# A decoder's second stage in one program block, with expert products in split parts

## The diff under test

The second stage becomes one program block, and tiles of the rounds and of the experts share SBUF. Eight of the sixteen zero fills are issued before the rounds, the other eight as soon as the experts' row counts are known. POOL scatters a block one round later, behind the power of the next block's row norm; the denominators are added by DVE instead of POOL. The statistics of the next block stand ahead of the router's work on DVE. Each expert product of f32 operands becomes three products of parts, high by high, high by low and low by high, of type float32r. The parts of the gate-up weights are made in the rounds (ACT copies, DVE subtracts), those of the down weights at their end (ACT and POOL), those of rows and activations in each tile (ACT copies, DVE subtracts). The PE reads the expert's number after the gate-up product of the tile before. Stores trail loads by seven tiles instead of four.

```diff
...
-        wgu, wd = sb("wgu", [P, E, DC, I2]), sb("wd", [P, E, DC, D])
+        wgu, wd_low = sb("wgu", [P, 2, E, DC, I2], F32R), sb("wd_low", [P, E, DC, D], F32R)
...
+        with ExitStack() as rounds:
+            def own(name, shape, dt=F32):
+                return rounds.enter_context(nc.sbuf_tensor("m_" + name, shape, dt))
+
+            ctx_t = [own(f"ctx_t{k}", [P, BT, D]) for k in range(2)]
...
+        with ExitStack() as tiles:
+            def own(name, shape, dt=F32):
+                return tiles.enter_context(nc.sbuf_tensor("m_" + name, shape, dt))
+
+            def own_some(n, name, shape, dt=F32):
+                return [own(f"{name}{i}", shape, dt) for i in range(n)]
+
+            wd_high, hs = own("wd_high", [P, E, DC, D], F32R), own_some(4, "hs", [P, D])
+            hT = own_some(2, "hT", [P, 2, DC, P], F32R)
+            gp, th, ur, ac = (own_some(2, n, [P, D]) for n in ("gp", "th", "ur", "ac"))
+            aT, ys = own_some(2, "aT", [P, 2, DC, P], F32R), own_some(2, "ys", [P, D])
+            past = [v[:].rearrange("p s t -> p (s t)")[:, 0:SLOT_TILES * E].rearrange("p (n e) -> p n e", e=E) for v in (eh, ev)]
+            mine = fk[:].rearrange("p s t -> p (s t)")[:, 0:2 * TILES * E].rearrange("p (n e) -> p n e", e=E)
+            full = fv[:].rearrange("p s t -> p (s t)")[:, 0:E * TILES].rearrange("p (e n) -> p e n", e=E)
+            TV, TK, TF, TY = (tiles.enter_context(nc.psum_tensor("m_" + n, [P, DC, BLK], F32)) for n in ("TV", "TK", "TF", "TY"))
             Yt = TY[:].rearrange("p c (j d) -> p (c j) d", d=D)
+            HT, GU, AT, YB = ([bank[:, k, :] for k in range(2)] for bank in (TV, TK, TF, TY))
+            N = SLOT_TILES
+            LOADS, STORES, LAG = 4, 2, 7
...
-                sp.dma_start(wgu[:], w_gu).then_inc(S("experts_in"), 16)
-                sp.dma_start(wd[:], w_down).then_inc(S("experts_in"), 16)
+                sp.dma_start(wgu[:, 1].bitcast(F32), w_gu).then_inc(S("experts_in"), 16)
+                sp.dma_start(wd_low[:].bitcast(F32), w_down).then_inc(S("experts_in"), 16)
...
+                sp.wait_ge(S("const"), 14)
+                for e in range(E):
+                    sp.dma_start(rows[E * ROOM + e * P:E * ROOM + (e + 1) * P, :], zeros[:]).then_inc(S("filled"), 16)
...
+                sp.wait_ge(S("table"), 1)
+                for e in range(E):
+                    end = sp.value_load(ends[0:1, e:e + 1], min_val=0, max_val=E * ROOM - P)
+                    sp.dma_start(rows[bass.ds(end, P), :], zeros[:]).then_inc(S("filled"), 16)
...
+                for i in range(N + LAG):
+                    if i < N:
+                        load(i)
+                    if i >= LAG:
+                        store(i - LAG)
...
-                def sums(b):
-                    pool.wait_ge(S("fk"), b + 1)
-                    pool.wait_ge(S("qscan"), b + 1)
+                def numerator(b):
                     pool.wait_ge(S("fv"), b + 1)
-                    nc.gpsimd.tensor_tensor(out=den[:], in0=fk[:], in1=qp[:, :, 0:SEQ], op=ALU.add).then_inc(S("den"), 1)
...
+                power(0, 0)
                 for f, y, r in STEPS:
-                    if f is not None:
-                        power(0, f)
                     if r is not None:
                         power(1, r)
                     if y is not None:
-                        sums(y)
+                        numerator(y)
                     if f is not None:
                         weighted(f)
                     if y is not None:
                         quotient(y)
-                    if r is not None:
-                        scatter(r)
+                    if f is not None and f + 1 < BLOCKS:
+                        power(0, f + 1)
+                    if r:
+                        scatter(r - 1)
+                scatter(BLOCKS - 1)
+
+                for n in range(4):
+                    experts = slice(n * E // 4, (n + 1) * E // 4)
+                    pool.wait_ge(S("wd_high"), n + 1)
+                    nc.gpsimd.tensor_tensor(out=wd_low[:, experts], in0=wd_low[:, experts].bitcast(F32), in1=wd_high[:, experts].bitcast(F32),
+                                            op=ALU.subtract).then_inc(S("wd_low"), 1)
...
+                PARTS = ((0, 0), (0, 1), (1, 0))
...
+                def gate_up(i, e):
+                    pe.wait_ge(S("x_hTl"), i + 1)
+                    if i >= 2:
+                        pe.wait_ge(S("x_gp"), i - 1)
+                        pe.wait_ge(S("x_ur"), i - 1)
+                    nc.tensor.matmul(GU[i % 2], ones3[:], bgu[:, e, :].rearrange("q e c -> q (e c)"), start=True, stop=False)
+                    for c in range(DC):
+                        for k, m in PARTS:
+                            last = nc.tensor.matmul(GU[i % 2], hT[i % 2][:, k, c, :], wgu[:, m, e, c, :].rearrange("p e c -> p (e c)"), start=False,
+                                                    stop=c == DC - 1 and (k, m) == PARTS[-1])
+                    last.then_inc(S("x_gu"), 1)
...
+                def down(i, e):
+                    if i == 0:
+                        pe.wait_ge(S("wd_low"), 4)
+                    pe.wait_ge(S("x_aTl"), i + 1)
+                    if i >= 2:
+                        pe.wait_ge(S("x_y"), i - 1)
+                    nc.tensor.matmul(YB[i % 2][:, 0:D], ones3[:], bdn[:, e, :].rearrange("q e c -> q (e c)"), start=True, stop=False)
+                    for c in range(DC):
+                        for k, m in PARTS:
+                            last = nc.tensor.matmul(YB[i % 2][:, 0:D], aT[i % 2][:, k, c, :], (wd_high, wd_low)[m][:, e, c, :].rearrange("p e c -> p (e c)"),
+                                                    start=False, stop=c == DC - 1 and (k, m) == PARTS[-1])
+                    last.then_inc(S("x_dn"), 1)
...
+                expert = {0: chosen(0)}
+                for i in range(-3, N):
+                    if i + 3 < N:
+                        rows_T(i + 3)
+                    if 0 <= i + 2 < N:
+                        gate_up(i + 2, expert[i + 2])
+                        if i + 3 < N:
+                            expert[i + 3] = chosen(i + 3)
+                    if 0 <= i + 1 < N:
+                        act_T(i + 1)
+                    if i >= 0:
+                        down(i, expert.pop(i))
...
+                def weights_high(e):
+
+                    act.wait_ge(S("experts_in"), 32)
+                    nc.scalar.activation(wgu[:, 0, e], wgu[:, 1, e].bitcast(F32), ACT.Copy).then_inc(S("w_high"), 1)
...
+                        weights_high(r)
...
+                for n, (read, count) in enumerate((("vT", BLOCKS), ("vT", BLOCKS), ("fT", BLOCKS), ("kvp", BT * BLOCKS))):
+                    act.wait_ge(S(read), count)
+                    if n == 3:
+                        act.wait_ge(S("fv"), BLOCKS)
+                        act.wait_ge(S("ev"), BLOCKS)
+                    experts = slice(n * E // 4, (n + 1) * E // 4)
+                    nc.scalar.activation(wd_high[:, experts], wd_low[:, experts].bitcast(F32), ACT.Copy).then_inc(S("wd_high"), 1)
...
+                    dve.wait_ge(S("qscan"), b + 1)
+                    dve.wait_ge(S("fk"), b + 1)
+                    nc.vector.tensor_tensor(out=den[:], in0=fk[:], in1=qp[:, :, 0:SEQ], op=ALU.add).then_inc(S("den"), 1)
...
+                def weights_low(e):
+                    dve.wait_ge(S("w_high"), e + 1)
+                    nc.vector.tensor_tensor(out=wgu[:, 1, e], in0=wgu[:, 1, e].bitcast(F32), in1=wgu[:, 0, e].bitcast(F32),
+                                            op=ALU.subtract).then_inc(S("w_low"), 1)
...
+                statistics(0, 0)
                 for f, y, r in STEPS:
-                    if f is not None:
-                        statistics(0, f)
                     if r is not None:
                         residual(r)
                         statistics(1, r)
                     if y is not None:
                         scans(y)
                         reciprocal(y)
+                    if r:
+                        weights_low(r - 1)
+                    if f is not None and f + 1 < BLOCKS:
+                        statistics(0, f + 1)
                     if r is not None:
                         choose(r)
                         place(r)
                 tile_table()
...
-        with ExitStack() as two:
-            HT, GU, AT, YB = ([two.enter_context(nc.psum_tensor(f"m_{n}{i}", [P, BLK], F32)) for i in range(2)] for n in ("HT", "GU", "AT", "YB"))
-            block = two.enter_context(nc.Block())
...
-                for i in range(N + LOADS):
-                    if i < N:
-                        load(i)
-                    if i >= LOADS:
-                        store(i - LOADS)
...
-                    if i + 3 < N:
-                        rows_T(i + 3)
-                    if 0 <= i + 2 < N:
```

(120 more changed lines are left out.)

152 lines of the change are left out of this document (27 added, 125 removed).

## The program it belongs to

```python
def _layernorm(x, axis=-1, eps=1e-05):
    m = jnp.mean(x, axis=axis, keepdims=True)
    v = jnp.var(x, axis=axis, keepdims=True)
    return (x - m) / jnp.sqrt(v + eps)

# x is (64, 64, 256): 4096 rows; stage 2 is the second and third of six lines
x = x + _L0_attn_ref(_layernorm(x), ...)
x = x + _L0_xattn_ref(64, 64, 256, w, u, _layernorm(x), ctx_2048)
x = x + _L0_ffn_ref(_layernorm(x), ...)
x = x + _L1_attn_ref(_layernorm(x), ...)
x = x + _L1_xattn_ref(_layernorm(x), ctx_2048, ctx_2048, ...)
x = x + _L1_ffn_ref(_layernorm(x), ...)

# _L0_xattn_ref: one step along the 64 positions
no = jnp.maximum(o, u + kt); A = jnp.exp(o - no); E = jnp.exp(u + kt - no)
y = (A * p + E * vt) / (A * q + E)
no2 = jnp.maximum(w + o, kt); A2 = jnp.exp(w + o - no2); E2 = jnp.exp(kt - no2)
p, q, o = A2 * p + E2 * vt, A2 * q + E2, no2

# _L0_ffn_ref: 8 experts, the best two of each row, widths 256 -> 512 -> 256
logits = h @ router_weight.T + router_bias
top_vals, top_idx = jax.lax.top_k(logits, TOP_K)
top_w = jax.nn.softmax(top_vals, axis=-1)
gate_up = jnp.einsum('th,ehj->etj', h, gate_up_proj) + gate_up_proj_bias[:, None, :]
gate = jnp.minimum(gate_up[..., ::2], LIMIT)
up = jnp.clip(gate_up[..., 1::2], -LIMIT, LIMIT)
act = (up + 1.0) * gate * jax.nn.sigmoid(gate * ALPHA)
expert_out = jnp.einsum('eti,eih->eth', act, down_proj) + down_proj_bias[:, None, :]
out = jnp.einsum('te,eth->th', scores, expert_out)
```

## The kernel as it stood

| | before |
|---|---|
| time, median of 3 runs | 3397.26 us (3390.83 to 3399.89) |
| time of the profiled execution | 3393.23 us, span 3391.5 us |
| granted PE clock, mean | 0.94 |
| busy, whole span | PE 86%, DVE 76%, POOL 63%, ACT 55% |
| router of the first and the last of 8 rounds (first m_lg) | 1616.4 us, 1833.5 us: 31.0 us a round |
| DVE reciprocal of the denominators, one a round | 6.55 us |
| scatter, 8 issues a round | 0.96 us each, 1.27 us apart |
| last scatter issued, first row load issued | 1847.51 us, 1869.54 us |
| expert tiles, first and last output copy (m_ys, 72) | 1885.5 us, 2180.0 us: 4.15 us a tile |
| PE idle just before the tiles' gate-up bias | 12.4 us in all, 0.17 us a tile |
| DVE in an expert tile | four operations of 0.42 to 0.43 us |

### One profiled run, no edit

One profiled execution on the slowest core, in us unless ns is written; L12 is line 12 of the kernel. 1 busy time (PEld: TensorE's weight loads), 2 busy tenths in 40 slices (PEclk: granted clock), 3 DMA queues, 4 the chain that ended last, 5 costly groups with the idle time before them and its releaser, 6 DMA issues. The chain is left out here.

```text
span 3391.5 us, 67589 instructions
## 1 busy us (share of the span) xinstructions
PE 2902.9 (86%) x21544; PEld 2283.8 (67%) x21576; DVE 2573.7 (76%) x5629; ACT 1870.9 (55%) x4009; POOL 2139.2 (63%) x2622
## 2 busy tenths in 40 slices
PE   6788999999999999997772899657788888888878
PEld 3667888888888888884442444335666666666667
DVE  6667888888888888884564333258999999999983
ACT  5667878787777878873330233234444444444432
POOL 5666666666666666664774000149989898989881
PEclk8989999999999999998885999867999999999999
DMA  4345444444444434433211212300000000000000
GB/s 135 131 140 165 134 146 138 141 135 146 132 142 135 150 126 149 138 104 139 81 69 59 64 63 64 120 20 16 18 20 22 20 21 20 21 20 21 14 9 10
DMA packets 178638, 287.98 MB, mean 85 GB/s; under 512 B 42255, under 2 KB 103832, under 8 KB 177707
## 3 DMA queue, kind: packets, MB, share of 16 engines
q1 hardware_dynamic: 172206, 267.46, 24.6%
q0 software_dynamic: 6144, 16.79, 1.5%
HBM read 221.99 MB, written 53.78 MB: 81 GB/s over the span
## 5 line engine op out<-in xcount | busy, mean ns | idle before, releaser
L1657 POOL TENSOR_TENSOR l_prod<-l_sco,l_kv 128x256 f32<-128x256 f32 x512 | 442.0, 904 | 83.7 <-DVE l_sco L2160 83.7
L717 DVE SCALAR_TENSOR_TENSOR a_cq<-a_PQ,a_taps,a_cq 128x504 f32<-128x504 f32 (+2 forms) x384 | 281.9, 734 | 129.7 <-ACT a_cq L583 120.6
L1650 POOL TENSOR_TENSOR l_prod<-l_q,l_kv 128x256 f32<-128x256 f32 x512 | 363.8, 748 | 10.5 <-DVE l_att L2168 7.6
L717 DVE SCALAR_TENSOR_TENSOR a_ck<-a_PK,a_taps,a_ck 128x504 f32<-128x504 f32 (+2 forms) x384 | 280.8, 731 | 10.3 <-ACT a_ck L583 1.1
L341 POOL TENSOR_TENSOR a_tq<-a_cq,a_tq 128x512 f32<-128x512 f32 x128 | 166.0, 1297 | 154.3 <-ACT a_tq L589 154.3
L411 PE MATMUL a_PQ<-a_x_hi,a_wqk 128*128 (+1 forms) x512 | 203.2, 438 | 51.7 <-POOL a_wqk L292 39.4
L328 POOL TENSOR_TENSOR a_hrs<-a_hve,a_neghalf 128x8 f32<-128x8 f32 x128 | 209.7, 1638 | 22.9 <-DVE a_hve L734 22.9
L484 PE MATMUL a_Y<-a_wo,a_og_parts 128*128 128x256 f32 x1536 | 206.3, 284 | 11.7 <-POOL a_og_parts L335 11.7
L1612 POOL MEMSET l_neghalf<- 128x2 f32 x1 | 0.1, 100 | 335.1 <-POOLq L2247 335.1
L411 PEld LDWEIGHTS a_X<-a_wv,a_xb 128*128 128x128 f32 x1536 | 199.9, 188 | 12.1 <-issue 1.1
L411 PE MATMUL a_X<-a_wv,a_xb 128*128 128x256 f32 x1536 | 204.1, 282 | 0.7 <-DMA a_xb<-a_x_lo 0.7
(11 more groups left out here) (392 smaller groups left out, 8545.1 us busy)
## 6 DMA issues: line engine op xcount, KB each, us to landing
a_wqk<-qk_parts SPq DMA_DIRECT2D x112, 512.0 KB, 3.3
a_wv<-v_parts SPq DMA_DIRECT2D x56, 512.0 KB, 3.8
a_wg<-g_parts SPq DMA_DIRECT2D x112, 256.0 KB, 3.3
a_wo<-o_parts SPq DMA_DIRECT2D x112, 256.0 KB, 2.9
a_dr<-decays SPq DMA_DIRECT2D x256, 64.0 KB, 2.6
m_hs<-sorted_rows SPq DMA_DIRECT2D x72, 128.0 KB, 2.0
sorted_outs<-m_ys SPq DMA_DIRECT2D x72, 128.0 KB, 1.7
qk_parts<-a_wqk SPq DMA_DIRECT2D x16, 512.0 KB, 3.1
```

Source lines behind the costliest of these rows:

```text
L717: nc.vector.scalar_tensor_tensor(out=acc, in0=src, scalar=taps[p][:, tap + k:tap + k + 1], in1=acc, op0=ALU.mult, op1=ALU.add).then_inc(s_ ...
L1650: nc.gpsimd.tensor_tensor(out=prod[:, h], in0=qv[:, h:h + 1, :].to_broadcast([P, H, HD]), in1=kk, op=ALU.mult).then_inc(S("E_pqk"), 1)
L1657: nc.gpsimd.tensor_tensor(out=prod[:, h], in0=sco[:, h:h + 1, :].to_broadcast([P, HD, H]), in1=vv, op=ALU.mult).then_inc(S("E_pav"), 1)
```

## Measured

Run time went down by 2.3%.

| | before | after |
|---|---|---|
| time, median of 4 runs | 3394.05 us (3388.6 to 3399.89) | 3316.22 us (3310.46 to 3320.89) |
| ratio after to before | | 0.977 (95% interval 0.9745 to 0.9794) |
| profiled execution, span | 3391.5 us | 3308.7 us |
| router of the first and the last round (m_lg) | 1616.4, 1833.5 us | 1617.6, 1818.3 us |
| last scatter issued | 1847.51 us | 1832.33 us |

What follows compares the result with a forecast made beforehand. Bounds: a GpSimd, VectorE and TensorE loop in the rounds, TensorE in the expert tiles. Savings 45 + 17 + 5 + 24 = 91 us, taken as 83 after contention, gave 3,314 us, between 3,282 and 3,350.

Steps and rivals of the forecast that it cites:

- less 8 us: Whole kernel: of the 91 us summed, some will be lost to contention, so 83 us less was said.
- Product form: Expert tiles: six split instructions replace four, taking 0.4 us off the gate-up and 0.25 us off the down product per tile.
- Register read: Expert tiles: reading the expert's number behind the gate-up saves perhaps 0.1 us more of the 0.17 us idle.
- Between the stages: Last scatter to first load: with early fills and no program start between, the load follows 3 to 4 us behind, 17 us less.
- Rounds: Recurrence rounds of 31 us: GpSimd loses denominator work and waits, VectorE gains 2.5 us; 3 us each for eight, 24 us less.
- Last norm: Last round: the second row norm's wait of about 5 us behind eight scatter issues of 1.27 us goes.
- VectorE's extra work: Tiles: 2.55 us, below 3.5 us, harmless; rival: a new loop in rounds and tiles gives 3,410 us; slower 0.03.

## Review

### Why the total was right and several of its terms were not

The time was forecast at 3,314 us and is 3,316.22 us; the forecast sum was made of 45 us in the tiles, 17 us between the stages, 5 us in the last round and 24 us in the others, less 8 us. The main cause of the gain is the expert tile: 4.148 us before, 3.407 us after, 52.6 us of the 82.8 us by which the two profiles differ. It has two parts: split products in the place of plain ones (0.468 us), and row loads that are no longer late (0.273 us). The forecast had the first, and of the second only a register read.

- **Product form: the mechanism was right, the size was off.** The forecast took 0.65 us a tile off for six float32r instructions in the place of four f32 ones. With the plain f32 products put back alone a tile took 3.875 us instead of 3.407 and the kernel 3342.3 us: 0.468 us a tile. From start to next start the gate-up went from 1.82 us to 1.49 (0.33, not 0.4) and the down product from 0.97 to 0.82 (0.15, not 0.25). The forecast put every new instruction at the common spacing, 0.23 and 0.12 us. The first of each group stands 0.1 us further from the second in both kernels (0.34 us in the gate-up now, 0.53 before, where the others stand 0.43 apart); the measured length of the old groups had that in it, and the sum for the new ones lacked it twice. Also, 72 x 0.65 is 47 us, not 45. The Trainium skill, page "FP8 and Floating Point Precision", section "TensorE Precision Notes", says that a true FP32 product takes four passes through the array, high and low part with high and low part. By that rule three parts do three quarters of the work; the gate-up stretch fell to 0.82 of its length in these traces, with the longer first step in both lengths, so they agree in direction and nearly in size.
- **Register read: not a term of its own.** The forecast gave about 0.1 us a tile to the expert's number being read behind the product, because PE idled 0.17 us a tile ahead of the gate-up bias. With the read put back ahead of the product alone a tile took 3.407 us, exactly as without; with plain products too, 3.876 against 3.875 us. So this step failed for the changed kernel. But no row load is late in those runs. In the kernel before the rows landed just ahead of their transposes, the read stood behind PE's wait for them, and no bias product came less than 0.89 us behind a landing; with stores at four tiles and the read moved it was 0.41 us. The idle time came from late rows and the read together. From the start of the transposes to the start of the bias the kernel before lost about 15 us over the tiles, of the 19 us by which it was longer there than the run with plain products. What the read alone would have given, with the stores left at four tiles, no run shows.
- **Store distance: not in the forecast, and with the read a third of the tile's gain.** With stores four tiles behind the loads, alone, a tile took 3.718 us and the kernel 3333.4 us: 0.311 us a tile, 22 us over the tiles. SyncE issues loads and stores in one order, and a load behind a store waited for the output copy (0.4 us), the 1.08 us from the store's issue to its own, and 2.0 us of landing, which together are as long as a tile (3.46 us). In the form with plain products the late loads, with the read behind them, are 0.273 us of the 4.148, 19 us over the tiles: that is the kernel before less the run with plain products, and neither was run with the distance alone altered. The waits for row loads were in the trace before, 1.7 us ahead of PE's matmuls in 260 us of tiles and 5.9 us ahead of its weight loads; the forecast took them for none. The Trainium skill, page "DMA: Bandwidth & Descriptors", section "Anatomy of one DMA — SWDGE (gpsimd) path", puts a fixed cost of about 2.0 us on a DMA of that path, and the moving of the bytes on top. These loads of 128 KB go by SyncE's queue and took 2.0 us in all (median), so the sum goes by the measurement.
- **Between the stages: right.** 17 us forecast, 18.7 us measured. With all sixteen fills put behind the scatters, still in one block, the first load came 14.6 us later; the other 4.1 us are put down to the start of a second block by difference.
- **Rounds: too large, and for a wrong reason.** 29 us were forecast for the eight rounds and the last norm, 16.4 us came between the first and the last router, and 14 us in three other runs with the same rounds. From y transposes to y transposes a middle round had been 31.1 to 33.6 us, once 36.4, and is 30.7 to 30.8 us, in the other three 30.8 to 31.4. The forecast named a loop through POOL, DVE and PE and priced it by POOL's work; the traces after show DVE idle 8.0 us a round for the y transposes, PE idle 4.9 us for DVE's chosen experts and POOL idle 3.2 us for DVE's variance, so that what POOL lost was not what a round lost. The statistics and weight splitting that the change puts ahead of the router on DVE lie in it, 3.6 us between reciprocal and router. When the splitting was taken out of that place, the seven rounds took 198.7 us instead of 203.0 to 203.4 at the same granted clock (0.83 to 0.84): 0.3 to 0.9 us a round in the first four, where 1.2 to 1.5 had been expected. What else holds a round at 30.7 us is open.
- **Last norm: partly.** Five us were forecast for the second row norm no longer standing behind eight scatters. It still stands behind eight, now those of the block before: its power starts at 1809.31 us, 2.1 us after its variance is there (1807.05 to 1807.26 us), where it was 4.7 us. The last round got 2.5 us shorter (23.9 to 21.4 us).
- **VectorE's extra work: right that it does no harm in the tiles.** It has 16.0 of 25 us now, and past the first tiles (waits of 0.94 and 0.41 us) PE's matmuls wait for none of it.

So the total was right because misses cancelled. From the 91 us of the sum, the profiles show 7.6 us more in the tiles and 1.7 us more between the stages, 12.6 us less in the rounds (29 forecast, 16.4 measured), 2.1 us lost at the stage's start and its first tiles, and 2.8 us in the second layer: 82.8 us, where 8 us had been taken off the 91 for losses that were not named. The medians differ by 77.8 us; the profiled execution of the kernel after is the fastest of its four.

What stays open: the 14 to 16 us of the rounds were not divided among the scatter's new place, the denominator's new engine and the earlier statistics; the 0.273 us were not divided between the store distance and the read; why the same rounds ran at 0.89 in one execution and at 0.83 in others is not known; and the runs with the fills moved, with the splitting moved and with the read put back were timed once each, so that they rest on their traces.

### What to carry to other kernels

Where one queue issues both loads and stores, the distance between them is a loop: store waits for output, load waits for store. Add the output copy, the issue gap and the landing time, compare that with the tile, and set the distance so that the store's output is long there; here three more tiles of distance, with no other edit, were worth 22 us over the tiles. An idle time that the profile calls "issue" may be a short step, like a register read, standing behind a wait: look at what landed just before it. Size a change of instructions from start to next start in both kernels, the first step of a group by itself. And before an edit is blamed or praised for a change of the granted clock, look at the same stretch in runs that left it alone.

### What the runs showed of the hardware

- The split float32r products of 512 columns follow each other at 0.23 us in the tiles, at granted clock 1.00, as they did in the first stage; the step from the first of a group to the second is 0.34 us. Six of them and the step to the next take 1.49 us, where four f32 instructions need 1.82 us (0.43 us apart, the first step 0.53 us).
- The same rounds ran at a mean granted clock of 0.89 in one execution and of 0.83 to 0.84 in three executions of kernels that differ elsewhere, in rounds of 30.7 to 30.8 us and of 30.8 to 31.4 us. The Trainium skill, page "TensorE: Matmul & The Clock Gate", section "What's actually happening", says that the array is throttled by default and that activity releases it; the traces show both levels in this stretch (four f32 instructions in 1.98 us, and in 3.78 us in the run with the splitting moved). What decides between the two was not tried.
- A read of a register by PE from SBUF in the stream of a tile cost nothing that the tile's length shows when the rows were early, in two positions and with both product forms (3.407 us twice, 3.876 and 3.875 us). Behind a wait for rows it shows: the bias product came 0.89 us behind the landing at the earliest with the read between them, and 0.41 us with the read elsewhere, in two kernels that differ in the products too. The same kind of read on SyncE lies in the 1.08 us between a store's issue and the next load's.
